# A graph network's edge kernel: the order of sums and weights in TensorE's slots

### Which function is being tuned?

```python
emb = radial_embedding(edge_length)                  # 8 Gaussians of the edge's length
h = silu(emb @ mlp_w0 + mlp_b0)
h = silu(h @ mlp_w1 + mlp_b1)
w = (h @ mlp_w2 + mlp_b2).reshape(-1, 4, MUL)        # weights of the edge, MUL = 32
xs, xv = s @ W_up0, einsum('nmc,mk->nkc', v, W_up1)  # scalars and vectors of the nodes
ss, vv = xs[senders], xv[senders]                    # gathered by edge
m0 = w[:, 0] * ss
m1 = w[:, 1][:, :, None] * ss[:, :, None] * Y1[:, None, :]
m2 = w[:, 2][:, :, None] * vv
m3 = w[:, 3] * einsum('emc,ec->em', vv, Y1)
msg = segment_sum(concatenate([m0, m3, m1, m2]), receivers)
out = layernorm(x + msg @ W_out)
```

### What does the change do?

In each of the seven slots of TensorE's chunk, `sum_messages` of the slot's group moves ahead of `edge_weights` of the group two further on, and so ahead of the placing, projecting and hidden matmuls that stand behind the weights. The number of instructions, their operands and the waits that each helper makes stay the same.

```diff
+                sum_messages(k, b, at, 0)
                 edge_weights(k, b, at, 2)
                 if from_chunk(at, 1):
                     place_windows(*back(k, b), at_back)
                 if has_next(at):
                     hidden(*nxt, at_next, 0, 0)
                     hidden(*nxt, at_next, 0, 1)
-                sum_messages(k, b, at, 0)
-
+
+                sum_messages(k, b, at, 1)
                 edge_weights(k, b, at, 3)
                 if from_chunk(at, 1):
                     project_out(*back(k, b))
                 if has_next(at):
                     hidden(*nxt, at_next, 0, 2)
                     hidden(*nxt, at_next, 0, 3)
-                sum_messages(k, b, at, 1)
...
+                sum_messages(k, b, at, 4)
                 edge_weights(k, b, at, 6)
                 if has_next(at):
                     hidden(*nxt, at_next, 1, 3)
-                sum_messages(k, b, at, 4)
-
+
+                sum_messages(k, b, at, 5)
                 if has_next(at):
                     edge_weights(*nxt, at_next, 0)
-                sum_messages(k, b, at, 5)
                 if at == CHUNKS - 1:
                     sum_flags()
 
+                sum_messages(k, b, at, 6)
                 if has_next(at):
                     edge_weights(*nxt, at_next, 1)
-                sum_messages(k, b, at, 6)
```

More of the change, by code:

```diff
@@ L719, in chunk @@
                     hidden(*nxt, at_next, 0, 3)
-                sum_messages(k, b, at, 1)
+                sum_messages(k, b, at, 2)
                 edge_weights(k, b, at, 4)
@@ L724, in chunk @@
                     hidden(*nxt, at_next, 1, 0)
-                sum_messages(k, b, at, 2)
                 if has_next(at, 2):
                     transpose_rows(*after(k, b, 2), None if at is None else at + 2)
+                sum_messages(k, b, at, 3)
                 edge_weights(k, b, at, 5)
@@ L732, in chunk @@
                     hidden(*nxt, at_next, 1, 2)
-                sum_messages(k, b, at, 3)
+                sum_messages(k, b, at, 4)
                 edge_weights(k, b, at, 6)
```

### What did one profiled run look like?

How to read it: one execution, slowest core, us unless ns; L and a number is a source line. 1 busy time by engine, 2 the same in 40 slices (tenths; PEclk the granted TensorE clock), 3 DMA queues, 4 the chain that set the end, 5 groups by cost and what they waited for, 6 DMA issues and landing times. The chain is left out here.

```text
span 3996.9 us, 61706 instructions
## 1 busy us (share of the span) xinstructions
PE 3023.7 (76%) x15117; PEld 1982.2 (50%) x15396; DVE 2633.0 (66%) x7411; ACT 1225.3 (31%) x2031; POOL 2954.0 (74%) x3141
## 2 busy tenths in 40 slices
PE   6877777777777777777777777777777777777777
PEld 5545444445544445444445444545544455444454
DVE  4766666666666666666666666666666666666667
ACT  3332332323332323333323333323333323332322
POOL 3777777777777777777777777777777777777774
PEclk8999899889888888888889888889888889888888
DMA  7222222222222222222222222222222222222221
GB/s 222 60 59 58 59 58 62 62 63 63 61 62 63 63 63 63 61 62 63 63 62 63 61 62 63 62 63 63 61 62 63 63 63 62 61 61 63 62 62 48
DMA packets 244263, 262.14 MB, mean 66 GB/s; under 512 B 103844, under 2 KB 194105, under 8 KB 244105
## 3 DMA queue, kind: packets, MB, share of 16 engines
q0 software_dynamic: 100000, 205.00, 18.9%
q1 hardware_dynamic: 131318, 50.39, 4.9%
q10 hardware_dynamic: 12914, 6.40, 0.6%
HBM read 241.29 MB, written 26.61 MB: 67 GB/s over the span
## 5 line engine op out<-in xcount | busy, mean ns | idle before, releaser
L533 POOL DMA_INDIRECT rows<-projected,idx x3125 | 2949.4, 944 | 991.5 <-issue 945.1
L864 ACT ACTIVATE h<-hid_ps,bias 128x448 f32<-128x448 f32 x896 | 567.3, 633 | 2182.1 <-PE hid_ps L641 1656.5
L658 PE MATMUL w_ps<-w_diag,h 128*128 128x256 f32 x3136 | 917.8, 420 | 106.1 <-DVE place L1097 46.7
L674 PE MATMUL win_ps<-msg,one_hot 128*64 128x256 f32 x6250 | 927.5, 420 | 2.2 <-DVE msg L1127 2.2
L654 PE MATMUL w_ps<-b_rows,ones_bf 128*128 128x512 bf16 x505 | 220.9, 437 | 826.5 <-DVE msg L1127 826.3
L658 PEld LDWEIGHTS w_ps<-w_diag,h 128*128 128x128 f32 x3136 | 672.7, 215 | 95.7 <-issue 0.3
L674 PEld LDWEIGHTS win_ps<-msg,one_hot 128*64 128x64 f32 x6250 | 407.5, 146 | 551.9 <-issue 375.3
L654 PEld LDWEIGHTS w_ps<-b_rows,ones_bf 128*128 128x128 bf16 x784 | 76.5, 98 | 1194.1 <-DVE msg L1127 785.1
L1113 DVE TENSOR_TENSOR dot<-rows,unit_ps 128x384 f32<-128x384 f32 x784 | 424.8, 542 | 172.6 <-DMA rows<-projected,idx 168.6
L641 PE MATMUL hid_ps<-h,w_diag 128*128 128x448 f32 x896 | 456.5, 616 | 0.0
L1121 DVE TENSOR_REDUCE dot_sum<-dot 128x128 f32<-128x384 f32 x784 | 455.2, 581 | 0.0
(11 more groups left out here) (115 smaller groups left out, 2161.6 us busy)
## 6 DMA issues: line engine op xcount, KB each, us to landing
rows<-projected,idx POOLq DMA_INDIRECT x3125
old_sum<-node_sum SPq DMA_DIRECT2D x112, 64.0 KB
node_sum<-new_sum SPq DMA_DIRECT2D x112, 64.0 KB
ln_in<-node_sum SPq DMA_DIRECT2D x98, 64.0 KB, 1.9
node_sum<-in_x SPq DMA_DIRECT2D x1, 6250.0 KB, 22.8
out_nodes<-ln_out SPq DMA_DIRECT2D x97, 64.0 KB
x_ring<-in_x ACTq DMA_DIRECT2D x24, 256.0 KB, 4.1
projected<-proj SPq DMA_DIRECT2D x24, 256.0 KB, 4.3
```

The costliest lines, as they stand in the source:

```text
L533: pool.indirect_dma_start(rows[b][g][:, v - g * GT, :], None, table[:, :], bass.IndirectOffsetOnAxis(ap=idx[b][:, v:v + 1], axis=0))\
L658: last = nc.tensor.matmul(bank[:, 2 * P * j:2 * P * (j + 1)], h2[b][:, t * P:(t + 1) * P], w2_diag[:, :], start=False, stop=j == 1)
L674: last = nc.tensor.matmul(win_ps[s * WINDOW:(s + 1) * WINDOW, 0:MSG], one_hot[b][:, v, :], msg[g][:, v - g * GT, 0:MSG], start=v < 2, stop ...
L864: nc.scalar.activation(to[:, i * HCOL:(i + 1) * HCOL], hid_ps[n % 2][:, 0:HCOL], ACT.Silu, bias=bias01[:, layer:layer + 1]).then_inc(hid_c ...
```

### What were the times without the change?

| | |
|---|---|
| median of 3 runs | 4000.12 us |
| the profiled execution's own time | 3998.63 us |
| its span | 3996.9 us |
| TensorE matmul, busy | 3023.7 us (76%) |
| TensorE weight load, busy | 1982.2 us (50%) |
| VectorE, busy | 2633.0 us (66%) |
| ScalarE, busy | 1225.3 us (31%) |
| GpSimd, busy | 2954.0 us (74%) |
| mean granted clock of TensorE | 0.892 |

### What did the forecast say?

From chunk 16 VectorE's loop, 35.25 us a chunk, was taken to set the end, just above the gathers. Delays of the reciprocal and window addition, together about 2.2 us in each of 96 chunks, 210 us, gave 4205 us, range 4120 to 4290.

### Faster or slower?

The kernel now needs 4.0% more time.

The kernel after takes 4159.52 us (median of 4 runs, 4158.11 to 4166.21) against 3999.68 us before: ratio 1.0403, 95% interval 1.0388 to 1.0419. It is 160 us slower. The profiled execution, the slowest of the four, has a span of 4164.5 us (before 3996.9) and a mean granted clock of TensorE of 0.881 (before 0.892).

A forecast was written before the change was run, and what follows sets the result against it.

The forecast's parts named there:

- The first term: Slot 4: the sums ahead of the hidden matmul make VectorE's layer-norm reciprocal start about 2 us later in each chunk.
- The second term: Slot 2: one more sum ahead of the output projection delays VectorE's window addition by 0 to 1 us a chunk.
- The way to the other side: Slot 4: earlier sums keep TensorE fast, VectorE's loop falls to the gathers' pace, about 3966 us; chance of faster 0.06.
- The gathers' floor: GpSimd's 28 gathers a chunk, 34.9 us, limit VectorE's loop from below, 0.35 us under it; 96 chunks make 34 us.

### Why the prediction had the right cause and too large a loss

The kernel became 160 us slower (4159.52 us against 3999.68); forecast were 205 us more (4205 us, range 4120 to 4290). The path was named rightly, and both terms of the sum were too large.

The main cause is one slot. In slot 4 of the seven (0 to 6) in TensorE's chunk the sum of message 4 was put ahead of the hidden matmul, whose SiLU stands ahead of the layer norm's square root on ScalarE, for which VectorE's reciprocal waits. With slot 4 alone changed in the kernel before, the time was 4157.97 us; with slot 4 alone put back in the changed kernel, 4005.17 us, where the kernel before took 4005.08 us on the same chip. VectorE's wait ahead of the reciprocal rose from 317.0 to 475.6 us, by 158.6 of the 167.6 us between the two profiled spans.

Point by point:

- That VectorE's loop and not the gathers sets the end once the layer norms begin was right. The reading was that its index casts lie 35.25 us apart where 28 gathers take 34.9 us (unrounded, 944 ns and 0.305 us give 34.97). After, the casts lie 37.06 us apart, and GpSimd, which waited 8.4 us for index casts before, waits 189.0 us.
- That nothing changes before the norms was right: the first reciprocal starts at 657.0 us before and at 658.6 us after, the last index cast at 3934.1 and 4099.0 us.
- The first term, the reciprocal "about 2 us later" in each chunk, was too large, and most of the excess comes from it. The sum of slot 4 did take 1.98 us behind an idle stretch of 5.42 us, but the weights start 1.91 us behind its start, and the hidden matmul after them took 1.57 us in place of 1.70. From the slot's first matmul to the SiLU it is 5.62 us against 3.84, that is 1.78 us more. Over the run the term is 158.6/97 = 1.64 us a chunk, where 2 us would have made 194 us: 35 us too many.
- The second term is a step that failed. It put 0 to 1 us of delay a chunk on the window's addition, because one more sum stands ahead of the output projection; the total of 2.2 us a chunk counts some 0.2 us of it, 19 us over 96 chunks. The margin did shrink, from about 1 us to 0.1 us in the chunk looked at, but was not used up: VectorE waited for the projection 6.3 us in the whole run before and 8.2 us after, in 4 of 112 chunks. Nor did the store and the loads behind the addition come later by much: the wait ahead of the layer norm's moments and the one ahead of the clipping of the edges' radial input just before it (L994) were 456.4 and 326.9 us before, 457.5 and 332.8 us after, 0.07 us a chunk more together. With slot 4 put back they were 479.9 and 312.1 us: the other six slots shift idle time from one wait to the other, and the time stays at 4005.17 us. The first term alone, as measured, gives nearly the whole loss.
- That VectorE would not wait for later weights was right: 1.4 us in all. Those weights have a whole message of slack.
- The way to the other side, TensorE kept at its fast clock through slot 4, did not come. The granted clock in three stretches of the changed kernel (length; busy us and instructions of TensorE, its weight load, VectorE, ScalarE and GpSimd; then the clock as a share of full speed, the DMA share and GB/s):

```profile
2010.40:2014.20 3.80, 3.80 (x18) 2.02 (x17) 0.39 (x1) 0.63 (x1) 2.88 (x4) 1.00 0.31 63
2019.60:2025.10 5.50, 5.45 (x15) 2.77 (x15) 2.71 (x8) 0.00 (x0) 4.00 (x5) 0.51 0.17 48
2025.10:2027.50 2.40, 2.33 (x14) 1.26 (x13) 0.00 (x0) 2.20 (x4) 1.89 (x2) 1.00 0.20 55
```

  Slot 4 (the second stretch) runs at half the clock after TensorE has idled 5.42 us, and at full clock from about 2025. Putting the sums first does not shorten the idle stretch, since sum and weights wait for the same message; it only puts the sum onto the path at half the clock, 1.98 us where the same sum takes 1.08 us at the full clock. The Trainium skill, TensorE: Matmul & The Clock Gate, section "What's actually happening", has two clocks, 1.2 GHz after idling and 2.4 GHz when busy; the trace agrees, with 0.51 and 1.00.

- The gathers' floor was put at 34 us under the kernel before, 3966 us; with 34.97 us for 28 gathers the same sum gives 27 us. With the hidden matmul moved ahead of the sum the reciprocal's wait fell to 0.5 us, VectorE waited 602.9 us for gathers, and the time was 3986.15 us, 19 us under the 4005.08 us of the kernel before beside it. The last index casts of the changed kernel with slot 4 put back (as fast as the kernel before) and of the one with the hidden matmul first, and from there on the latter's wait for gathers:

```profile
L1022 DVE CAST idx<-row_ps x112: 169/177/277, 18.9 to 3940.1; 128x28 int32<-128x28 f32 x112
L1022 DVE CAST idx<-row_ps x112: 171/176/295, 19.3 to 3910.5; 128x28 int32<-128x28 f32 x112
DVE dot L1113 <- DMA rows<-projected,idx: 14.1, 7, 3.6
```

  The last cast comes 29.6 us earlier, but the end only 20.3 us earlier (spans 4004.7 and 3984.4 us): behind the last cast VectorE still waits 14.1 us for the last gathers, where the kernel with slot 4 put back waits for none. So the floor is there, and the end of the kernel gives a third of the gain back; the sum had no term for that.

The link from the hidden matmul to the reciprocal includes a table load on ScalarE. The Trainium skill, ScalarE: Activation LUTs, section "What ACT_TABLE_LOAD costs", gives about 1283 ns for the load and with a drain about 2.66 us for a switch. Here the load is 1.28 us, and from the SiLU's end (2025.27 + 0.63) to the first function of the new set (2027.22) it is 1.32 us; the larger figure does not show on this path, and the measurement decides.

### What carries over to other kernels?

When work is reordered on an engine that is idle a quarter of the time, look not only at its load but at who waits for each thing that it makes: a matmul that feeds a chain through another engine to the limiting one belongs ahead of work with a whole round of slack, and if it doesn't need the event that the slot waits for, ahead of that wait. Here a sum that VectorE never waits for cost about 160 us when it was put in front, and the matmul behind it, put in front in its turn, made the kernel 0.43% faster than before. An estimate of lost margin is a loss only when the margin is used up, so compare it with what the waiting engine is doing meanwhile.

### What did the runs show of the hardware?

Two things were not expected. The same four sums (eight passes) take 1.98 us after TensorE has waited 5.42 us for a message and 1.08 us when it has been busy. So a wait of TensorE can be paid a second time by the work behind it, which runs at half the clock, and if this work is on the path it lengthens it. It need not be the first work behind the wait. One slot later in the same chunk of the changed kernel TensorE waited 3.15 us; the sums straight behind that ran at the full clock (1.00), and the weights behind them at half of it (0.52), 1.91 us where they take 1.03 us at the full clock:

```profile
2030.59 1.08 PE L674 MATMUL win_ps<-msg,one_hot 128*64 128x256 f32 x8 [3.15 <-DVE msg L1127]
...
2031.85 1.91 PE L658 MATMUL w_ps<-w_diag,h 128*128 128x256 f32 x4
```

And the gathers kept one cadence wherever GpSimd waited for nothing: 944 ns each on average and 0.30 to 0.31 us between them in the kernel before, the kernel after and the one with the hidden matmul first, though VectorE waited 168.6, 156.8 and 602.9 us for them there.
